# Exponential buffers and GpSimd's order in block-sparse attention: seven buffers for four, a computed order of masks and additions, and two more row sums moved from TensorE to GpSimd

## The chip, the cores and the metric

The kernel runs on one core of a Trainium2 chip. The metric is device time in microseconds (us). Engines are called by their profile names: PE (TensorE matmuls), PEld (its weight loads), ACT (ScalarE), DVE (VectorE), POOL (GpSimd), SP (SyncE, which issues the transfers).

## The reference

Two layers over x of 2 x 2048 tokens by 1024, all float32. The change lies in the attention of the first:

```
x = x + layernorm(attention(layernorm(x)))        # 32 query heads, 8 key groups, head dimension 32
x = x + layernorm(ffn(layernorm(x)))              # dense base + top-2 of 8 low-rank experts

scores = q @ k.T / 32
scores = where(mask, scores, -max)                # query block i sees key block j (64 tokens each) iff j <= i
probs  = softmax(scores)                          #   and (i - j < 16 or (j + 1) % 8 == 0), causal inside a block
ctx    = probs @ v
```

## The kernel before, in words

Three program blocks run one after the other: `project` (q, k, v), `attend`, and `finish` (division by the softmax sums, dense layer, norms, experts). The change is in `attend`, from about 640 to 2280 us of the profiled span.

**Units and rounds.** Attention is cut into 64 units: 16 rounds, one per batch and key group, of four units each, one per 512 queries. I call the four kinds of unit u0 to u3, by how far back their keys reach. A unit treats four query heads at once.

**Slots.** A unit's keys come in 128-key tiles. `PLAN` says which tiles share an exponential buffer (128 x 4 heads x 512 queries) and in which order; one buffer filled is a slot. u0 to u3 have 3, 7, 9 and 10 slots, 29 in a round, 464 in all. I write slot 3.8 for the slot of u3 that has number 8, counted from 0. Each slot has a role: TAKEN (one of the unit's first two, which POOL adds to each other), POOLED (POOL adds it onto `total`), or WEIGHED (PE sums it over the keys, by matmuls against `ones`).

**What each engine does for slot k.** PE computes the scores of slot k+1 for four heads (L1157, three PSUM buffers `ps_s`), between them chunks of the row maxima of later units (L1125, L1134, L1136, reduced by DVE). Then it multiplies slot k's exponentials by v (`weigh_v`, L1177). A WEIGHED slot's exponentials are also multiplied by `ones` (`sum_slot`, L1186), and once per unit POOL's `total` of the unit before is (`sum_total`, L1186). ACT takes the exponentials of slot k+1 (L1034) from PSUM into a buffer, once PE and POOL are done with what the buffer held; before the change there are four buffers, used in turn. POOL sets masked entries to zero (`fix`, L942 causal, 128 wide in every head; L947 the edge of the 16-block window, 64 or 128 wide), adds buffers onto `total` (L960, L974), and for 32 weight-splitting jobs subtracts the high part (`split_low`, L928). Those jobs run beside attention: ACT makes the high part right after the exponentials of slot 2 of every u1 and u3 (`split_high`, L1022).

**Order.** Every engine's order is fixed in the program. PE waits in front of `weigh_v` for the slot's masks. POOL takes its instructions strictly one after another, so a mask waits for whatever was written ahead of it. Before the change POOL's loop, at slot k, writes the additions of slot k, then the masks of slot k+1, then `add_first_two`, then `split_low`.

**The end of the stage.** The last unit is a u3. After `sum_total` of it, ACT copies the sums, then runs `context.high`; POOL runs `context.low` (L556), and PE starts the first dense product with it (L581). `context` owns the tiles `ctx_t` and `inv`, filled by SP in the last unit, and `ctx_hi` and `ctx_lo`.

Of the kernel before, what the change touches and what calls it, by code (L numbers as in the profile page):

```python
# [24 lines left out]
F32 = mybir.dt.float32  # L25
# [469 lines left out]
class Context:  # L495
# [4 lines left out]
    def __init__(self, nc, ctx, o_in, sum_in, inv_dram, wd):  # L500
        sb = lambda name, shape: ctx.enter_context(nc.sbuf_tensor(name, shape, F32))
        sem = lambda name: ctx.enter_context(nc.semaphore(name))
        self.o_in, self.inv_dram = o_in, inv_dram
        self.o = [sb(f"ctx_t{i}", [P, KC, P]) for i in range(2)]
        self.inv = [sb(f"inv{i}", [P, KC, P]) for i in range(2)]
# [6 lines left out]
        self.wd = wd  # L512
        self.hi, self.lo = (ctx.enter_context(nc.sbuf_tensor(f"ctx_{k}", [P, KC, P], F32R)) for k in ("hi", "lo"))
        self.ps_d = ctx.enter_context(nc.psum_tensor("ps_d", [P, HID], F32))
# [84 lines left out]
def place_maxima(phases, chunks):  # L599
# [46 lines left out]
    [((8,), TAKEN), ((4,), TAKEN), ((7,), POOLED), ((5,), WEIGHED), ((3,), POOLED), ((6,), WEIGHED),  # L646
     ((9, 0), POOLED), ((10, 1), WEIGHED), ((11, 2), POOLED)],
    [((12,), TAKEN), ((11,), TAKEN), ((7,), POOLED), ((8,), WEIGHED), ((9,), POOLED), ((10,), WEIGHED),
# [23 lines left out]

def attend(nc, masks, ident, q_hi, q_lo, k_hi, k_lo, v_in, o_out, sum_out, w_dense, w_all, wd, wa, context):
# [16 lines left out]
    def keys_of(piece, role):  # L690

        key, start, mid, end, at = piece
        return slice(P // 2 if mid == start and role == WEIGHED else 0, P)

    def is_fixed(w, piece, role):
        key, start, mid, end, at = piece
        return key >= (w % UPB) * TPG or end > mid and keys_of(piece, role).start == 0
# [3 lines left out]
    adds, added_by = 0, []  # L701
    for gs, (w, pieces, role) in enumerate(slots):
        if role == TAKEN:
            if gs == phase0[w]:
                adds += 1 if slots[gs + 1][1][0][1] == 0 else 2
        elif role == POOLED:
            adds += len(pieces)
        added_by.append(adds)
# [5 lines left out]
    with ExitStack() as ctx:  # L714
# [9 lines left out]
        probs = [sb(f"probs{i}", [P, QPG, TG]) for i in range(4)]  # L724
# [81 lines left out]
        def _(sp):  # L806
# [65 lines left out]
            for k, w in enumerate(unit_of):  # L872
# [4 lines left out]
                if i == 1:  # L877
# [37 lines left out]
        def _(pool):  # L915
# [14 lines left out]
            def fix(gs):  # L930
# [5 lines left out]
                for piece in pieces:  # L936
# [3 lines left out]
                    if key >= (w % UPB) * TPG:  # L940
                        p = probs[gs % 4][:, :, at:at + P]
# [3 lines left out]
                    else:  # L945
                        p = probs[gs % 4][:, :, at + mid - start:at + end - start]
# [4 lines left out]
            def add_first_two(gs):  # L951

                w = slots[gs][0]
                into = total[w % 2]
                start = slots[gs + 1][1][0][1]
                if w >= 2:
                    pool.wait_ge(weighed, phase0[w - 1] + 2)
                pool.wait_ge(exp_done, (gs + 2) * QPG)
                pool.wait_ge(fix_done, fix0[gs + 2])
                pool.tensor_tensor(into[:, :, start:TG], probs[gs % 4][:, :, start:TG],  # L960
                                   probs[(gs + 1) % 4][:, :, start:TG], ALU.add).then_inc(added, 1)
                if start > 0:
                    pool.tensor_copy(into[:, :, 0:start], probs[gs % 4][:, :, 0:start]).then_inc(added, 1)

            def add(gs, n):

                w, pieces, _ = slots[gs]
                _, start, _, end, at = pieces[n]
                into = total[w % 2][:, :, start:end]
                if n == 0:  # L970
                    pool.wait_ge(exp_done, (gs + 1) * QPG)
                    pool.wait_ge(fix_done, fix0[gs + 1])
                pool.wait_ge(added, added_by[gs - 1] + n)
                pool.tensor_tensor(into, into, probs[gs % 4][:, :, at:at + end - start], ALU.add).then_inc(added, 1)  # L974

            fix(0)
            for k, (w, pieces, role) in enumerate(slots):
                parts = len(pieces) if role == POOLED else 0
                before = parts - 1 if w % UPB < 2 and parts > 1 else parts
# [4 lines left out]
                for n in range(before, parts):  # L984
                    add(k, n)
# [7 lines left out]
        def _(act):  # L993
# [30 lines left out]
            def exponents(gs, h):  # L1024
                w, pieces, _ = slots[gs]
                if gs >= 4 and h == 0:

                    act.wait_ge(weighed, gs - 3)
                    if slots[gs - 4][2] != WEIGHED:
                        act.wait_ge(added, added_by[gs - 4])  # L1030
# [3 lines left out]
                act.activation(probs[gs % 4][:, h, cols], ps_s[tile % 3][:, cols], ACT.Exp).then_inc(exp_done, 1)  # L1034
# [73 lines left out]
        def _(pe):  # L1108
# [52 lines left out]
            def weigh_v(gs):  # L1161
# [11 lines left out]
                for piece in pieces:  # L1173
                    key, start, mid, end, at = piece
                    keys = keys_of(piece, role)
                    for h in range(QPG):
                        mm = pe.matmul(ps_o[h * HD:(h + 1) * HD, start:end], v_sb[w // UPB % 2][keys, key, :],  # L1177
                                       probs[gs % 4][keys, h, at:at + end - start], start=(gs == phase0[w]),
# [15 lines left out]
            def sum_slot(gs):  # L1194
                w, pieces, role = slots[gs]
                for piece in pieces:
# [3 lines left out]
                    mm = weigh_ones(probs[gs % 4], keys_of(piece, role), start, end, at, not summed[w], False)  # L1200
# [481 lines left out]
```

## Time and profile before

| | us |
|---|---|
| median of 3 runs | 3176.08 (3176.05 to 3176.95) |
| the profiled execution, its time | 3174.21 |
| its span, first to last instruction | 3172.2 |
| busy in the span: PE, DVE, POOL, ACT | 3067.4, 2028.6, 1703.2, 1329.5 |
| mean granted TensorE clock | 0.983 of full speed |

The span is 2.0 us shorter than the execution's own time, which is 1.9 us under the median. Busy time counts an engine's instructions from start to end; times in the rows are from the span's start.

### The profile page before, as it was taken

The numbers are of one execution on the slowest core, as the hardware profiler recorded it, in microseconds if no ns is written. First come the engines' busy times: TensorE is split into PE (matmuls) and PEld (weight loads), VectorE is DVE, ScalarE is ACT, GpSimd is POOL, SyncE is SP. The second block draws the span as 40 slices with busy tenths as digits, with TensorE's granted clock in tenths as the row PEclk, the third lists the DMA queues.
The fourth block names the chain that finished last, engine by engine and source line by source line (L and its number), as shares of the span: only waits on it lengthen the run. The fifth ranks groups of instructions, "written<-read, shape, count | busy, mean of one in ns | idle before, by whom it ended". The sixth has DMA issues, their size and how long they took to land. (4 is left out here: it accounts for less than half of the span.)

```text
span 3172.2 us, 50811 instructions
## 1 busy us (share of the span) xinstructions
PE 3067.4 (97%) x18656; PEld 2166.8 (68%) x18656; DVE 2028.6 (64%) x4894; ACT 1329.5 (42%) x2535; POOL 1703.2 (54%) x1043
## 2 busy tenths in 40 slices
PE   6999999799999999999999999999789999999997
PEld 5888888655555555555555555555479999999996
DVE  7766776476666666676666766676255555555554
ACT  3222222146666666666666666666411111111111
POOL 2222222258888888888888888888612222222221
PEclk9999999889999999999999999999999999999998
DMA  5333332422212322223212322221163333222231
GB/s 179 124 113 122 121 128 74 119 59 74 62 45 70 82 58 59 63 70 81 60 39 73 79 69 57 55 69 53 51 207 80 80 80 80 80 80 80 80 80 40
DMA packets 213896, 259.85 MB, mean 82 GB/s; under 512 B 48144, under 2 KB 131472, under 8 KB 213648
## 3 DMA queue, kind: packets, MB, share of 16 engines
q1 hardware_dynamic: 213648, 256.61, 28.5%
q8 instruction: 148, 2.42, 0.3%
q14 instruction: 100, 0.82, 0.1%
HBM read 165.78 MB, written 90.24 MB: 81 GB/s over the span
## 5 line engine op out<-in xcount | busy, mean ns | idle before, releaser
L1034 ACT ACTIVATE probs<-ps_s 128x512 f32<-128x512 f32 (+2 forms) x1856 | 945.2, 577 | 505.0 <-PE ps_s L1157 474.7
L974 POOL TENSOR_TENSOR total<-total,probs 128x2048 f32<-128x2048 f32 (+6 forms) x288 | 810.1, 2813 | 29.1 <-POOL total L960 3.0
L1157 PE MATMUL ps_s<-qp,kp 97*128 97x512 f32 (+3 forms) x2368 | 758.6, 365 | 7.9 <-DMA qp<-max_row 4.5
L1157 PEld LDWEIGHTS ps_s<-qp,kp 97*128 97x128 f32 x2368 | 426.6, 191 | 284.2 <-ACT probs L1034 146.1
L1080 DVE CUSTOM_DVE_ANT_0 masked<-ps_d,mask_diag 128x512 bf16<-128x512 f32 (+3 forms) x686 | 432.4, 636 | 189.6 <-PE ps_d L1125 174.4
L1125 PE MATMUL ps_d<-kp,qp 96*128 96x512 f32 (+3 forms) x1196 | 470.7, 400 | 18.0 <-DMA ident_sb<-ident_dram 15.9
L1177 PE MATMUL ps_o<-probs,v_a 128*32 128x512 f32 (+7 forms) x4736 | 474.1, 492 | 11.6 <-POOL probs L947 5.8
L1084 DVE TENSOR_REDUCE part_max<-ps_d 128x1 f32<-128x512 f32 (+1 forms) x510 | 316.6, 621 | 147.6 <-PE ps_d L1125 145.2
L1383 POOL TENSOR_TENSOR rstd<-var_eps,minus_half_f 128x1 f32<-128x1 f32 x96 | 52.8, 550 | 552.2 <-DVE var_eps L1455 552.2
L324 POOL TENSOR_TENSOR swapped<-swapped,cos_sin 128x512 f32<-128x512 f32 x80 | 128.9, 1611 | 352.1 <-DVE swapped L413 352.1
L960 POOL TENSOR_TENSOR total<-probs 128x1536 f32<-128x1536 f32 (+1 forms) x64 | 275.0, 4297 | 42.1 <-ACT probs L1034 39.4
L1125 PEld LDWEIGHTS ps_d<-kp,qp 96*128 96x128 f32 x1196 | 229.6, 193 | 99.3 <-DVE part_max L1080 36.4
L942 POOL TENSOR_SCALAR_AFFINE_SELECT probs<-probs 128x512 f32<-128x512 f32 x256 | 161.6, 637 | 234.0 <-ACT probs L1034 234.0
L1080 DVE CUSTOM_DVE_ANT_0 masked<-ps_m,mask_diag 128x512 bf16<-128x512 f32 (+3 forms) x338 | 214.8, 636 | 86.8 <-PE ps_m L1125 84.7
L474 PE MATMUL ps_qk<-xt_hi,wqk_hi 128*128 128x512 f32 x640 | 256.6, 401 | 2.1 <-DVE xt_lo L388 1.4
L474 PE MATMUL ps_qk<-xt_hi,wqk_lo 128*128 128x512 f32 x640 | 254.6, 398 | 0.0
L474 PE MATMUL ps_qk<-xt_lo,wqk_hi 128*128 128x512 f32 x640 | 253.2, 396 | 0.0
L1125 PE MATMUL ps_m<-kp,qp 96*128 96x512 f32 (+3 forms) x596 | 237.9, 399 | 0.8
L364 ACT ACTIVATE raw<-ps_qk,bqk 128x512 f32<-128x512 f32 x80 | 55.0, 688 | 395.0 <-PE ps_qk L474 387.7
L581 PE MATMUL ps_d<-wd_hi,ctx_hi 128*128 128x512 f32 x512 | 207.3, 405 | 10.0 <-DVE a_sb L1467 5.9
L1177 PEld LDWEIGHTS ps_o<-probs,v_a 128*32 128x32 f32 (+1 forms) x4736 | 105.4, 108 | 160.8 <-issue 57.6
L1084 DVE TENSOR_REDUCE part_max<-ps_m 128x1 f32<-128x512 f32 (+3 forms) x258 | 160.2, 621 | 83.0 <-PE ps_m L1125 81.9
(136 smaller groups left out, 5250.2 us busy)
## 6 DMA issues: line engine op xcount, KB each, us to landing
qp<-q_hi SPq DMA_DIRECT2D x128, 256.0 KB, 3.9
xin<-x_dram SPq DMA_DIRECT2D x32, 512.0 KB, 4.2
q_hi<-hi SPq DMA_DIRECT2D x64, 256.0 KB, 2.1
q_lo<-lo SPq DMA_DIRECT2D x64, 256.0 KB, 2.4
qp<-q_lo SPq DMA_DIRECT2D x64, 256.0 KB, 4.7
o_all<-o_sb SPq DMA_DIRECT2D x64, 256.0 KB, 3.8
ctx_t<-o_all SPq DMA_DIRECT2D x32, 512.0 KB, 6.5
inv<-inv_sums SPq DMA_DIRECT2D x128, 128.0 KB, 6.1
```

The costliest lines, as they stand in the source:

```text
L324: pool.tensor_tensor(swapped[r % 2][:], swapped[r % 2][:], cos_sin[j][:, 1, :], ALU.mult).then_inc(sin_done, 1)
L474: mm = pe.matmul(ps_qk[(j * QK_TILES + r) % 4][:], w[:, k, r * P:(r + 1) * P], x_t[j][:, k, :], start=(k == 0 and part == 0), stop=(k == K ...
L581: mm = pe.matmul(bank, parts[x_part][:, k, :], weights[w_part][:, k, cols], start=(j == 0), stop=(last and j == 3 * KC - 1))
L942: pool.affine_select(out=p, in_=p, compare_op=ALU.is_ge, fill=0.0, base=0, pattern=[[0, QPG], [1, P]], channel_multiplier=-1).then_inc(fix ...
L960: pool.tensor_tensor(into[:, :, start:TG], probs[gs % 4][:, :, start:TG], probs[(gs + 1) % 4][:, :, start:TG], ALU.add).then_inc(added, 1)
L974: pool.tensor_tensor(into, into, probs[gs % 4][:, :, at:at + end - start], ALU.add).then_inc(added, 1)
L1034: act.activation(probs[gs % 4][:, h, cols], ps_s[tile % 3][:, cols], ACT.Exp).then_inc(exp_done, 1)
L1080: dve.tensor_tensor_reduce(masked[c // n_seg % 2][:, 0:width], bank[:, 0:width], mask_diag[:, 512 - width:512], 1.0, NEG, ALU.add, ALU.max ...
L1084: dve.reduce_max(part_max[:, h * TPG + tl, seg:seg + 1], bank[:, 0:segments[seg][1]], AX.X).then_inc(reduced, 1)
L1125: pe.matmul(bank[:, 0:width], query(h), k[0:3 * HD, start:start + width], start=True, stop=True).then_inc(chunk_done, 1)
L1157: mm = pe.matmul(ps_s[tile % 3][:, at:at + end - start], kp[w // UPB % 2][0:3 * HD + 1, key * P:(key + 1) * P], qp[w % 4][0:3 * HD + 1, h, ...
L1177: mm = pe.matmul(ps_o[h * HD:(h + 1) * HD, start:end], v_sb[w // UPB % 2][keys, key, :], probs[gs % 4][keys, h, at:at + end - start], star ...
```

## The change

It has five parts. (1) Seven buffers instead of four: the three new ones lie in memory that `context` uses only at the end (`ctx_t` and `inv` make two, numbers 4 and 5; `ctx_hi` and `ctx_lo` one, number 6). A slot takes the buffer that was filled longest ago; the last unit does without 4 and 5, since SP fills them then, and SP waits for their last readers first. (2) The rows of `PLAN` for slots 2.3 and 3.5 are POOLED, not WEIGHED. (3) Additions of more than 256 columns are issued as two halves of two heads each, which wait for the half before last instead of for the whole last one. (4) `place_adds` computes how many of these steps stand ahead of each slot's masks; `split_low` now stands right behind the masks of the slot after its own, wherever the additions are. (5) PE's interleaving rule `burst` sees the two changed roles: after slots 2.3 and 3.5 a score now comes ahead of each chunk, not behind it.

```diff
-    [((8,), TAKEN), ((4,), TAKEN), ((7,), POOLED), ((5,), WEIGHED), ((3,), POOLED), ((6,), WEIGHED),
+    [((8,), TAKEN), ((4,), TAKEN), ((7,), POOLED), ((5,), POOLED), ((3,), POOLED), ((6,), WEIGHED),
...
+def steps_of_sums(slots, phase0):
...
+        if role == TAKEN and gs == phase0[w] + 1:
+            steps += [(gs, "two", heads) for heads in (FIRST_HALF, SECOND_HALF)]
+            if pieces[0][1] > 0:
+                steps.append((gs, "copy", WHOLE))
+        elif role == POOLED:
+            for n, (_, start, _, end, _) in enumerate(pieces):
+                steps += [(gs, n, heads) for heads in ((FIRST_HALF, SECOND_HALF) if end - start > 256 else (WHOLE,))]
...
+def place_adds(slots, phase0, items_in, chunks, steps, added_by, before):
...
+        due = 0 if before[k] is None else added_by[before[k]]
+        if w > 0 and k == phase0[w] + 1:
+            due = max(due, added_by[phase0[w] - 1])
+        while done < len(steps) and steps[done][0] < k:
+            gs, n, heads = steps[done]
+            end = max(now, ready[gs]) + step_time(gs, n, heads)
+            if done >= due and gs > k - 5 and (not masks or end > ready[k] and end + masks > burst - 0.1):
+                break
+            now, done = end, done + 1
...
+    LENT = (4, 5)
+    held = [None] * 7
+        free = [b for b in range(len(held)) if w < UNITS - 1 or b not in LENT]
+        b = min(free, key=lambda b: -1 if held[b] is None else held[b])
...
-        probs = [sb(f"probs{i}", [P, QPG, TG]) for i in range(4)]
+        probs = [sb(f"probs{i}", [P, QPG, TG])[:] for i in range(4)] + context.spare
...
+                        for b in LENT:
+                            sp.wait_ge(weighed, held[b] + 1)
+                            sp.wait_ge(added, added_by[held[b]])
...
+            def add(i):
+                gs, n, heads = adds[i]
...
+                split = i > 0 and WHOLE not in (heads, adds[i - 1][2])
+                pool.wait_ge(exp_done, gs * QPG + heads.stop)
+                pool.wait_ge(fix_done, fix0[gs + 1])
...
+                    pool.wait_ge(added, i - 1 if split else i)
...
-            fix(0)
-            for k, (w, pieces, role) in enumerate(slots):
...
-                for n in range(before):
-                    add(k, n)
-                if k + 1 < NPH:
-                    fix(k + 1)
...
-                if k == phase0[w]:
-                    add_first_two(k)
-                if job_at(k) is not None:
-                    split_low(job_at(k))
+            for k in range(NPH):
+                for i in range(adds_before[k - 1] if k else 0, adds_before[k]):
+                    add(i)
+                fix(k)
+                if k > 0 and job_at(k - 1) is not None:
+                    split_low(job_at(k - 1))
+            for i in range(adds_before[NPH - 1], len(adds)):
+                add(i)
```

What this does to POOL's order is shown at three places. The first is a u1 of an early round, before the change: the last piece of the u0, the two first slots of the u1 added, `split_low` of the job, slot 1.2 added, then the mask of slot 1.4.

```order
L974 TENSOR_TENSOR total<-total,probs 128x4x128 [waits added]
L960 TENSOR_TENSOR total<-probs 128x2048 [waits fix_done,exp_done,weighed]
L928 TENSOR_TENSOR wa_sb_lo<-staged,wa_sb_hi 128x580 [waits w_high]
L974 TENSOR_TENSOR total<-total,probs 128x2048 [waits added,fix_done,exp_done]
L942 AFFINE_SELECT probs<-probs 128x4x128 [waits exp_done]
```

The same place after the change (`ctx_lent` and `ctx_spare` are the new buffers):

```order
L1054 TENSOR_TENSOR total<-total,probs 128x4x128 [waits added,fix_done,exp_done]
L1011 TENSOR_TENSOR wa_sb_lo<-staged,wa_sb_hi 128x580 [waits w_high]
L1046 TENSOR_TENSOR total<-ctx_lent 128x1024 [waits weighed,fix_done,exp_done] x2
L1054 TENSOR_TENSOR total<-total,ctx_spare 128x1024 [waits added,fix_done,exp_done] x2
L1025 AFFINE_SELECT probs<-probs 128x4x128 [waits exp_done]
```

`split_low`, which waits for ACT's high part, has moved from behind the addition of the two first slots to ahead of it; four halves stand between it and the mask of slot 1.4.

The second place is the middle of a round after the change, from the mask of slot 3.0 to the masks of slot 3.8.

```order
L1025 AFFINE_SELECT ctx_lent<-ctx_lent 128x4x128
L1054 TENSOR_TENSOR total<-total,ctx_lent 128x2x320 x2
L1046 TENSOR_TENSOR total<-ctx_lent,ctx_spare 128x1024 x2
L1030 AFFINE_SELECT probs<-probs 128x4x128
L1011 TENSOR_TENSOR wd_lo<-staged,wd_hi 128x512
L1054 TENSOR_TENSOR total<-total,probs 128x1024 x5
L1025 AFFINE_SELECT ctx_lent<-ctx_lent 128x4x128
L1030 AFFINE_SELECT ctx_lent<-ctx_lent 128x4x64
L1054 TENSOR_TENSOR total<-total,probs 128x1024
L1054 TENSOR_TENSOR total<-total,ctx_lent 128x2x384 x2
L1054 TENSOR_TENSOR total<-total,ctx_lent 128x4x64
L1025 AFFINE_SELECT ctx_spare<-ctx_spare 128x4x128
```

Before, two whole additions of 2048 stood between the mask of slot 3.2 and those of 3.6; now five halves do, and a sixth stands behind the masks of 3.6, all ahead of 3.8's.

The third place is the end of the last unit after the change, from the masks of slot 3.8 to `context.low`.

```order
L1025 AFFINE_SELECT probs<-probs 128x4x128 [waits exp_done]
L1030 AFFINE_SELECT probs<-probs 128x4x64
L1054 TENSOR_TENSOR total<-total,probs 128x1024 [waits added,fix_done,exp_done]
L1025 AFFINE_SELECT probs<-probs 128x4x128 [waits exp_done]
L1030 AFFINE_SELECT probs<-probs 128x4x64
L1054 TENSOR_TENSOR total<-total,ctx_spare 128x1024 [waits added,fix_done,exp_done] x2
L1054 TENSOR_TENSOR total<-total,probs 128x2x384 [waits added,fix_done,exp_done] x2
L1054 TENSOR_TENSOR total<-total,probs 128x4x64 [waits added,fix_done,exp_done]
L1054 TENSOR_TENSOR total<-total,probs 128x4x256 [waits added,fix_done,exp_done]
L1054 TENSOR_TENSOR total<-total,probs 128x4x192 [waits added,fix_done,exp_done]
L561 TENSOR_TENSOR ctx_lo<-ctx_lent,ctx_hi 128x1024 [waits ctx_hi_done]
```

Seven additions now stand behind the last masks. Before, none did:

```order
L974 TENSOR_TENSOR total<-total,probs 128x4x256 [waits added,fix_done,exp_done]
L974 TENSOR_TENSOR total<-total,probs 128x4x192 [waits added]
L942 AFFINE_SELECT probs<-probs 128x4x128 [waits exp_done]
L947 AFFINE_SELECT probs<-probs 128x4x64
L556 TENSOR_TENSOR ctx_lo<-ctx_t,ctx_hi 128x1024 [waits ctx_hi_done]
```

## Rows read from the trace of the kernel before

**Rows 1.** Busy time by engine, attention stage (stretch, length, busy, clock, DMA)

```profile
640.00:2300.00 1660.00, 1633.05 (x11400) 915.40 (x11399) 1108.72 (x2989) 1025.24 (x2074) 1349.70 (x786) 0.99 0.25 63
```

**Rows 2.** All waits of PE, 690 to 2230 us (total, times, longest)

```profile
PE ps_o L1177 <- POOL probs L942: 5.5, 30, 0.5
PE ps_o L1177 <- POOL probs L947: 0.6, 2, 0.3
```

**Rows 3.** The longest wait of ACT for POOL, 640 to 2300 us

```profile
ACT probs L1034 <- POOL total L960: 20.3, 14, 1.5
```

**Rows 4.** Timeline of PE: a slot without and a slot with a sum

```profile
1210.15 1.07 PE L1177 MATMUL ps_o<-probs,v_a 128*32 128x512 f32 x8
1211.14 0.50 PE L1157 MATMUL ps_s<-qp,kp 97*128 97x512 f32 x1
...
1213.42 1.06 PE L1177 MATMUL ps_o<-probs,v_a 128*32 128x512 f32 x8
...
1215.28 0.50 PE L1125 MATMUL ps_d<-kp,qp 96*128 96x512 f32 x1
```

**Rows 5.** POOL's additions by shape, 600 to 2350 us (busy, mean ns, idle before)

```profile
L974 POOL TENSOR_TENSOR total<-total,probs 128x2048 f32<-128x2048 f32 x80 | 367.5, 4594 | 8.0 <-POOL total L960 3.0 <-POOL total L974 2.8
...
L974 POOL TENSOR_TENSOR total<-total,probs 128x1024 f32<-128x1024 f32 x48 | 114.3, 2381 | 7.0 <-issue 0.4
L974 POOL TENSOR_TENSOR total<-total,probs 128x512 f32<-128x512 f32 x48 | 61.7, 1285 | 2.3
...
L974 POOL TENSOR_TENSOR total<-total,probs 128x768 f32<-128x768 f32 x16 | 29.3, 1832 | 1.3
L974 POOL TENSOR_TENSOR total<-total,probs 128x256 f32<-128x256 f32 x32 | 23.3, 728 | 2.5
```

**Rows 6.** Timeline of POOL in a u1: `split_low`, slot 1.2, mask of 1.4

```profile
1386.52 1.44 POOL L928 TENSOR_TENSOR wa_sb_lo<-staged,wa_sb_hi 128x580 fp32r<-128x580 f32 x1
1387.91 4.60 POOL L974 TENSOR_TENSOR total<-total,probs 128x2048 f32<-128x2048 f32 x1
1392.45 0.64 POOL L942 TENSOR_SCALAR_AFFINE_SELECT probs<-probs 128x512 f32<-128x512 f32 x1
```

**Rows 7.** Timeline of ACT, same round: `split_high`; exponentials of slot 2.7

```profile
1384.34 0.69 ACT L1022 ACTIVATE wa_sb_hi<-staged 128x580 fp32r<-128x580 f32 x1
...
1425.10 1.89 ACT L1034 ACTIVATE probs<-ps_s 128x448 f32<-128x448 f32 x4
```

**Rows 8.** Timeline of PE, same round: `weigh_v` of slots 1.4, 3.8, 3.9

```profile
1395.20 0.85 PE L1177 MATMUL ps_o<-probs,v_a 128*32 128x384 f32 x8
...
1464.87 0.96 PE L1177 MATMUL ps_o<-probs,v_a 128*32 128x256 f32 x16
...
1468.04 0.96 PE L1177 MATMUL ps_o<-probs,v_a 128*32 128x128 f32 x16
```

**Rows 9.** Timeline of POOL, same round: a chained addition, masks of slot 3.6

```profile
1448.59 4.59 POOL L974 TENSOR_TENSOR total<-total,probs 128x2048 f32<-128x2048 f32 x1 [0.17 <-POOL total L974]
1454.44 0.63 POOL L942 TENSOR_SCALAR_AFFINE_SELECT probs<-probs 128x512 f32<-128x512 f32 x1 [1.26 <-ACT probs L1034]
1455.03 0.41 POOL L947 TENSOR_SCALAR_AFFINE_SELECT probs<-probs 128x256 f32<-128x256 f32 x1
```

**Rows 10.** Timeline of POOL, last unit: the last mask

```profile
2273.44 0.41 POOL L947 TENSOR_SCALAR_AFFINE_SELECT probs<-probs 128x256 f32<-128x256 f32 x1
```

**Rows 11.** Timeline of ACT, last unit: exponentials of slots 3.8 and 3.9

```profile
2264.69 1.85 ACT L1034 ACTIVATE probs<-ps_s 128x448 f32<-128x448 f32 x4 [1.52 <-PE ps_s L1157]
2268.44 1.85 ACT L1034 ACTIVATE probs<-ps_s 128x448 f32<-128x448 f32 x4 [1.90 <-PE ps_s L1157]
```

**Rows 12.** Timeline of PE, last unit: `weigh_v` of 3.9, `sum_total`, first dense product

```profile
2273.91 1.72 PE L1177 MATMUL ps_o<-probs,v_a 128*32 128x128 f32 x16 [3.46 <-POOL probs L947]
...
2276.89 1.72 PE L1186 MATMUL ps_sum<-total,ones 128*32 128x512 f32 x8
2282.70 0.80 PE L581 MATMUL ps_d<-wd_hi,ctx_hi 128*128 128x512 f32 x1 [4.09 <-POOL ctx_lo L556]
```

More of the change, by code:

```diff
@@ L670, in phases_of, with keys_of, is_fixed @@
     return phases
+def keys_of(piece, role):
+    key, start, mid, end, at = piece
+    return slice(P // 2 if mid == start and role == WEIGHED else 0, P)
+def is_fixed(w, piece, role):
+    key, start, mid, end, at = piece
+    return key >= (w % UPB) * TPG or end > mid and keys_of(piece, role).start == 0
+WHOLE, FIRST_HALF, SECOND_HALF = slice(0, QPG), slice(0, QPG // 2), slice(QPG // 2, QPG)
+def steps_of_sums(slots, phase0):
+    steps = []
+    for gs, (w, pieces, role) in enumerate(slots):
+        if role == TAKEN and gs == phase0[w] + 1:
[5 more added lines that the diff above has]
+                steps += [(gs, n, heads) for heads in ((FIRST_HALF, SECOND_HALF) if end - start > 256 else (WHOLE,))]
+    return steps
@@ new lines, in place_adds, with chunk_columns, step_time, mask_time @@
+def place_adds(slots, phase0, items_in, chunks, steps, added_by, before):
+    columns = lambda k: sum(end - start for _, start, _, end, _ in slots[k][1]) if k < len(slots) else 0
+    def chunk_columns(w, c):
+        tl, h, seg = chunks[w % UPB][c]
+        return (QPG * BLOCK * edge_blocks(w % UPB) if h is None
+                else max_segments(w % UPB * TPG + tl)[seg][1])
+    def step_time(gs, n, heads):
+        _, pieces, _ = slots[gs]
+        if n == "copy":
+            return 0.6
+        _, start, _, end, _ = pieces[0 if n == "two" else n]
+        return 0.06 + (heads.stop - heads.start) * (end - start) * 0.00222
+    def mask_time(w, piece, role):
+        key, _, mid, end, _ = piece
+        if not is_fixed(w, piece, role):
+            return 0.0
+        return 0.64 if key >= (w % UPB) * TPG else 0.12 + 0.004 * (end - mid)
+    done, counts, now, began, ready = 0, [], 0.0, 0.0, [0.0] * (len(slots) + 1)
+    for k, (w, pieces, role) in enumerate(slots):
+        burst = began + 0.45 + 0.000451 * (QPG * columns(k + 1) + sum(
+            chunk_columns(unit, c) for what, unit, c in items_in[k] if what == "chunk"))
+        masks = sum(mask_time(w, piece, role) for piece in pieces)
+        due = 0 if before[k] is None else added_by[before[k]]
[7 more added lines that the diff above has]
+            now, done = end, done + 1
+        if masks:
+            now = max(now, ready[k]) + masks
+            burst = max(burst, now + 0.1)
+        counts.append(done)
+        passes = (2 if role == WEIGHED else 1) * columns(k) + (TG if w > 0 and k == phase0[w] + 1 else 0)
+        began = burst + 0.11 + 0.00172 * passes
+        ready[k + 1] = max(burst + 0.55, ready[k] + 0.05 + 0.00404 * columns(k + 1))
+    return counts
@@ L688, in attend @@
     chunk0 = [0, *itertools.accumulate(len(CHUNKS[w % UPB]) for w in range(UNITS))]
[L690 to L697, printed above, removed]
+    LENT = (4, 5)
+    held = [None] * 7
+    buffer, before = [], []
+    for gs, (w, _, _) in enumerate(slots):
+        free = [b for b in range(len(held)) if w < UNITS - 1 or b not in LENT]
+        b = min(free, key=lambda b: -1 if held[b] is None else held[b])
+        buffer.append(b)
+        before.append(held[b])
+        held[b] = gs
     fix0 = [0, *itertools.accumulate(sum(is_fixed(w, piece, role) for piece in pieces)
                                     for w, pieces, role in slots)]
[L701 to L708, printed above, removed]
+    adds = steps_of_sums(slots, phase0)
+    added_by = [sum(step[0] <= gs for step in adds) for gs in range(NPH)]
+    for w in range(UNITS):
+        added_by[phase0[w]] = added_by[phase0[w] + 1]
+    adds_before = place_adds(slots, phase0, items_in, CHUNKS, adds, added_by, before)
     items = prelude + [item for phase in items_in for item in phase]
@@ L945, in fix @@
                     else:
-                        p = probs[gs % 4][:, :, at + mid - start:at + end - start]
+                        p = probs[buffer[gs]][:, :, at + mid - start:at + end - start]
                         pool.affine_select(out=p, in_=p, compare_op=ALU.is_ge, fill=0.0, base=-BLOCK,
@@ L949, in fix @@
                                            ).then_inc(fix_done, 1)
-            def add_first_two(gs):
-                w = slots[gs][0]
+            def add(i):
+                gs, n, heads = adds[i]
+                w, pieces, _ = slots[gs]
                 into = total[w % 2]
[L955 to L974, printed above, removed]
-            fix(0)
@@ L1025, in exponents @@
                 w, pieces, _ = slots[gs]
[L1026 to L1030, printed above, removed]
+                if before[gs] is not None and h == 0:
+                    act.wait_ge(weighed, before[gs] + 1)
+                    if slots[before[gs]][2] != WEIGHED:
+                        act.wait_ge(added, added_by[before[gs]])
                 tile = gs * QPG + h
@@ L1199, in sum_slot @@
                         pe.wait_ge(sum_done, w)
-                    mm = weigh_ones(probs[gs % 4], keys_of(piece, role), start, end, at, not summed[w], False)
+                    mm = weigh_ones(probs[buffer[gs]], keys_of(piece, role), start, end, at, not summed[w], False)
                     assert summed[w] or (start, end) == (0, TG)
```

34 lines of the change are left out of this document (24 added, 10 removed).

## The prediction

> **What bounds the kernel now.** I read the busy time by stretch first: in the attention stage PE is busy 1633 of 1660 us and POOL 1350, 81% [rows 1]. The list of PE's waits follows: from 690 to 2230 us PE waits 6.1 us in all, each time for a mask of POOL [rows 2]. So PE's own work is the pace, 99.6% of 1540 us, and POOL is second, never far behind: a mask that comes later than today costs PE its lateness in full. ACT waited for POOL to free a buffer 20.3 us [rows 3], and none of that shows among PE's waits. Last come the timelines, for the price of a sum on PE and for the distance from each of POOL's starting points to the mask that PE needs.
>
> **What the change takes from PE.** A slot without a sum goes from 1210.15 to the next score at 1211.14, 0.99 us; one with a sum from 1213.42 to 1215.28, 1.86 us [rows 4]. A sum costs PE 0.87 us. 32 are removed, two a round: 27.8 us, of which 31 lie ahead of the last unit (27.0 us) and one in it.
>
> **What POOL gets.** Two more additions of 2048 a round, 4.59 us each [rows 5]: 9.2 us a round, 147 us in all, on 1350 us of busy time in a stage that would shrink to 1632 us. That is 92%, against 81% today. The mean still fits; what counts is the places where masks stand behind additions.
>
> A half of 1024 has the duration 2.381 us, two of them more than one 4.594 [rows 5]. A satisfied wait costs little: `split_low` takes 1.44 us, and the addition behind it, three waits and all, starts 1.39 us after it [rows 6], so instructions overlap by about 0.05 and a half costs 2.34 us from start to start. Today a chained addition also loses 0.17 us to its own predecessor [rows 9]; the split saves that. So 4.68 for two halves against 4.76 for a chained whole: splitting itself is nearly free. Bounds for a half: 2.27 (half of 4.54, no fixed cost) and 2.55 (2.381 + 0.17, if its waits are exposed); I take 2.34, as the satisfied wait is the nearest row.
>
> The Trainium skill (Perfetto Trace Analysis, GPSIMD Engine Instruction) says to time GpSimd by start-to-start spacing and not by reported duration. The rows agree: 1.39 against 1.44 us [rows 6].
>
> **First place: slot 1.4.** `split_low` now stands ahead of the addition of the u1's first two slots. It waits for ACT's high part, which ends at 1384.34 + 0.69 = 1385.03 [rows 7]; POOL, with nothing else in its queue that may pass, idles until then and starts at about 1385.1. Then 1.39 for it, four halves 9.36, the mask 0.64, 0.05 to PE: 1396.6. PE wants slot 1.4 at 1395.20 [rows 8]. Today that mask starts at 1392.45 [rows 6]. PE waits 1.4 us per round, and this does not depend on how loaded POOL is elsewhere. In the first round the clock is low and slots are longer, so I count 15: 20.6 us. The wait on `w_high` had cover before, the first-two addition ahead of it; this cover is what the move gives away.
>
> **Second place: slots 3.6 to 3.9.** POOL last idles in front of the mask of slot 2.7, whose exponentials end at 1425.10 + 1.89 = 1426.99 [rows 7]; start 1427.1. From there to the end of 3.8's masks the new order has no instruction that must wait for ACT. Steps from start to start: eight halves of 1024, 18.7; four of 768 at 1.79, 7.2 [rows 5]; two of 640, between the rows of 512 and 768, about 1.52, 3.0; small whole ones (256, 512, 256), 2.6; six masks 128 wide at 0.59 and four 64 wide at 0.36 [rows 9], 5.0; `split_low` 1.4; two exposed waits, 0.3. Sum 38.2: masks ready at 1465.3. PE wants 3.8 at 1464.87 [rows 8], less the 0.87 it saves at slot 3.5: 1464.0. Lateness about 1.3, part of it perhaps already met at 3.6. Then 3.9: PE comes 3.17 us after 3.8 [rows 8], and POOL needs 0.15 + 2.33 + 0.59 + 0.36 = 3.4 (an addition of 1024 stands between): 0.2 more. 1.6 us a round, in rounds 2 to 15: 22 us. The relief is that a wait of PE gives POOL time back only up to the next idle point, so the waits do not add from round to round.
>
> **Old waits.** Of today's 6.1 us [rows 2] about 2 should go, since a copy of 512 no longer stands ahead of a mask of u0. The other edits of attention I cost at nothing: the extra buffers end ACT's wait [rows 3], which PE did not feel; PE's new interleaving puts a score 0.2 us earlier in two slots that feed no mask. If that cover fails, it is 0.2 x 32 = 6 us at most.
>
> **The end of the stage.** In the last unit five buffers are left, and slot 3.9 takes the one of 3.4, whose second half addition stands behind 3.8's masks. Exponentials of 3.8 end at 2264.69 + 1.85 = 2266.54 [rows 11]. Then masks 1.05, half 2.38, 0.1 to ACT, exponentials 1.85, masks 1.05: 2273.0, like today's 2273.85 [rows 10]. But now additions follow: 2 x 2.34 + 2 x 1.79 + (0.17 + 0.73) + (0.17 + 2.38) + (0.17 + 1.83) = 13.7 [rows 5, 9]. `sum_total` starts at 2286.8 instead of 2276.89 [rows 12], 9.9 later; less the sum saved at 3.5, 0.9: +9.0. Nothing covers it: ACT copies the sums ahead of `context.high`, POOL's `context.low` follows, and PE waited 4.09 us for that even today [rows 12]. SP's new waits for buffers 4 and 5 (slots 2.7 and 2.8 of the unit before) end some 14 us after today's loads and have until the sums, about 25 us more: nothing.
>
> **Sum.** -27.0 + 20.6 + 22 - 2 + 9.0 = +22.6, say +23. The profiled execution would take 3174.2 + 23 = 3197; the median stood 1.9 us over it: **3199 us**, 0.7% slower.
>
> **The rivals.**
>
> *The masks are in time.* If a half cost under 2.2 us and ACT's high part came before POOL was ready for it, both waits vanish: -27.8 - 4 + 9 = -23, 3153 us. For it: the mean load of 92%. Against it: POOL idle in front of `w_high` is bound to ACT's program order, and 2.2 lies under every row. It decides for faster once the waits of a round are below about 0.7 us together. 0.08.
>
> *One wait of the two.* With half = 2.27 the first place falls by 0.3 to 1.1 and the second by about 0.8: -27 + 16 + 11 - 2 + 8 = +6, 3182. If one place has no wait at all, -27 + 21 - 2 + 9 = +1, 3177. 0.16.
>
> *POOL becomes the pace.* If every half pays 0.17 + 0.05 for its waits, four of them add 0.9 at the first place and fourteen 3.1 at the second: 15 x 0.9 + 14 x 3.1 = 57 more, 3256 us. Against it: the satisfied waits of [rows 6]. 0.08.
>
> The Trainium skill (GPSIMD Engine Reference, Performance versus the Vector engine) advises against elementwise additions on this engine and measures 4497 ns for one of 2048 where the rows have 4594. By the page's figure the eight halves of the second place would take about 0.4 us less, an estimate that leaves most of the wait.
>
> **How the numbers follow.** 0.68 for the forecast with its own range of 3186 to 3214 (steady part 14 +- 12 by 0.03 us in a half, end 9 +- 3), 0.16, 0.08 and 0.08 as above. The range of 3175 to 3216 takes in the second rival and leaves out the first and third. 0.2% is 6.4 us, about what a measurement of this kernel can tell from no change: faster 0.08, same 0.15 (most of the second rival), slower 0.77.
>
> **What the profile after would show.** PE's sums against `probs` fewer by 256 matmuls; PE's wait for L1025 near 1.4 us once a round in front of slot 1.4, with POOL idle before L1011 for ACT's high part; a wait near 1.3 us for the masks of 3.8 and 0.2 for 3.9; POOL without idle time from 2.7's mask to 3.8's; halves 2.34 us apart; seven additions behind the last masks while PE waits some 10 us. It is wrong if the halves run closer than 2.25, if the first-two addition starts before L1011, or if PE's distance between slots of the same kind grew for another reason.

## The result, and the profile after

The changed kernel takes 3208.4 us (median of 4 runs, 3207.1 to 3209.9), the one before 3176.1 (median of 4 beside them). The ratio is 1.0102 with a 95% interval of 1.0085 to 1.012: slower by 32 us. The profiled execution took 3208.42 us, 34.2 more than that of before, with a span 34.5 longer. The forecast was 3199, which is 23 us slower than before.

First the attention stage in one row, as in [rows 1].

```profile
640.00:2300.00 1660.00, 1601.08 (x11081) 896.64 (x11085) 1108.80 (x2986) 1021.91 (x2069) 1503.69 (x1048) 0.99 0.24 62
```

PE has less to do, as intended. But of these 1660 us it was busy 1601 where it had been busy 1633: nearly all the rest it waited. POOL rose from 1350 to 1504 us, 91%. In [rows 2] PE's waits came to 6.1 us. Now, from 690 to 2250 us (total, times, longest):

```profile
PE ps_o L1252 <- POOL probs L1025: 15.5, 17, 1.3
PE ps_o L1252 <- POOL probs L1030: 11.6, 24, 1.0
PE ps_o L1252 <- POOL ctx_lent L1025: 7.5, 9, 1.3
PE ps_o L1252 <- POOL ctx_lent L1030: 5.9, 12, 0.9
PE ps_o L1252 <- POOL ctx_spare L1025: 3.5, 4, 1.3
PE ps_o L1252 <- POOL ctx_spare L1030: 3.5, 7, 1.2
```

That is 47.5 us, all for masks: L1025 is the diagonal mask, L1030 that of an edge block. The three names are only the buffers.

**First place.** POOL waits in front of `split_low`. All its waits for that (same stretch):

```profile
POOL wa_sb_lo L1011 <- ACT wa_sb_hi L1097: 25.8, 8, 3.2
POOL wd_lo L1011 <- ACT wd_hi L1097: 22.2, 7, 3.2
```

Fifteen of them, 48.0 us: 3.2 us of idle time each, on an engine that is busy 91% of the stage. One round on POOL, the part that [rows 6] show of before, with ACT's and PE's rows of the same moment:

```profile
1392.10 1.42 POOL L1011 TENSOR_TENSOR wa_sb_lo<-staged,wa_sb_hi 128x580 fp32r<-128x580 f32 x1 [3.23 <-ACT wa_sb_hi L1097]
1393.48 4.73 POOL L1046 TENSOR_TENSOR total<-probs,ctx_lent 128x1024 f32<-128x1024 f32 x2
1398.18 4.72 POOL L1054 TENSOR_TENSOR total<-total,ctx_lent 128x1024 f32<-128x1024 f32 x2
1402.86 0.62 POOL L1025 TENSOR_SCALAR_AFFINE_SELECT probs<-probs 128x512 f32<-128x512 f32 x1
```

```profile
1391.34 0.69 ACT L1097 ACTIVATE wa_sb_hi<-staged 128x580 fp32r<-128x580 f32 x1
```

```profile
1403.54 0.85 PE L1252 MATMUL ps_o<-probs,v_a 128*32 128x384 f32 x8 [1.27 <-POOL probs L1025]
```

ACT's high part ends at 1392.03, `split_low` starts 0.07 later, four halves and the mask follow without a gap, and PE starts `weigh_v` of slot 1.4 on the mask's end, 1.27 us late. From ACT's end to PE's start are 11.5 us; the forecast had 11.6. Only eight of the fifteen rounds are like this one. In the other seven the job is 512 wide and not 580, as here in the next round:

```profile
1495.19 1.27 POOL L1011 TENSOR_TENSOR wd_lo<-staged,wd_hi 128x512 fp32r<-128x512 f32 x1 [3.17 <-ACT wd_hi L1097]
```

There `split_low` takes 0.15 us less, and PE waits 1.06 to 1.10 us, against 1.25 to 1.30 in the eight.

**Second place.** POOL from the mask of slot 2.7 to that of 3.8:

```profile
1434.73 0.63 POOL L1025 TENSOR_SCALAR_AFFINE_SELECT probs<-probs 128x512 f32<-128x512 f32 x1 [0.80 <-ACT probs L1109]
...
1452.70 11.77 POOL L1054 TENSOR_TENSOR total<-total,probs 128x1024 f32<-128x1024 f32 x5
...
1471.78 0.73 POOL L1054 TENSOR_TENSOR total<-total,ctx_lent 128x256 f32<-128x256 f32 x1 [0.46 <-ACT probs L1109]
...
1473.06 0.41 POOL L1030 TENSOR_SCALAR_AFFINE_SELECT ctx_spare<-ctx_spare 128x256 f32<-128x256 f32 x1
```

And PE at slots 3.8 and 3.9, as in [rows 8]:

```profile
1473.52 0.96 PE L1252 MATMUL ps_o<-ctx_spare,v_a 128*32 128x256 f32 x16 [1.18 <-POOL ctx_spare L1030]
...
1476.99 0.96 PE L1252 MATMUL ps_o<-probs,v_a 128*32 128x128 f32 x16 [0.22 <-POOL probs L1030]
```

The chain takes 38.7 us (38.2 forecast), five halves in a row 2.35 each, and PE waits 1.18 and 0.22 (1.3 and 0.2 forecast). This round is the slowest of its kind. POOL stood idle 0.46 us ahead of its last small addition, where the other rounds have 0.17; the profile names ACT's exponentials, but why this round alone has it the trace doesn't show. In the other thirteen rounds the chain takes 38.3 to 38.5 us and PE waits 0.90 to 0.95 us for slot 3.8. Already ahead of 3.6 it waits 0.14 to 0.46 us.

All halves of 1024 in one row (600 to 2350 us), to be held against the rows of 2048 and 1024 in [rows 5]:

```profile
L1054 POOL TENSOR_TENSOR total<-total,probs 128x1024 f32<-128x1024 f32 x157 | 371.9, 2386 | 4.4 <-POOL total L1050 1.6 <-POOL total L1054 0.2
```

Their duration is 2.386 us and they stand 2.35 apart. The Trainium skill (Perfetto Trace Analysis, GPSIMD Engine Instruction) says to time GpSimd by start-to-start spacing; the trace agrees: whoever adds durations counts 0.04 us too much for each, 0.3 for the eight halves of the second place.

**In front of slot 1.0.** One wait grew that I had not placed. POOL at the end of a u0, before the change:

```profile
1375.75 0.61 POOL L963 COPY total<-probs 128x512 f32<-128x512 f32 x1
1376.31 1.22 POOL L942 TENSOR_SCALAR_AFFINE_SELECT probs<-probs 128x512 f32<-128x512 f32 x2
```

and after it:

```profile
1382.69 1.23 POOL L1025 TENSOR_SCALAR_AFFINE_SELECT probs<-probs 128x512 f32<-128x512 f32 x2
1383.86 0.62 POOL L1050 COPY total<-probs 128x512 f32<-128x512 f32 x1
1384.65 2.38 POOL L1054 TENSOR_TENSOR total<-total,probs 128x1024 f32<-128x1024 f32 x1 [0.18 <-POOL total L1050]
```

In both kernels the addition of four times 256 follows, and then the mask of slot 1.0. The copy has moved from ahead of the two masks of slot 0.2 to behind them, and so into the way of the mask of 1.0. From the last mask of 0.2 to the end of that of 1.0 POOL took 3.11 us before (1377.53 to 1380.64) and takes 3.70 now (1383.92 to 1387.62).

**The end.** POOL from the last mask, then ACT's last exponentials, then PE ([rows 10 to 12]):

```profile
2297.32 0.41 POOL L1030 TENSOR_SCALAR_AFFINE_SELECT probs<-probs 128x256 f32<-128x256 f32 x1
2297.70 4.67 POOL L1054 TENSOR_TENSOR total<-total,ctx_spare 128x1024 f32<-128x1024 f32 x2
2302.34 3.56 POOL L1054 TENSOR_TENSOR total<-total,probs 128x768 f32<-128x768 f32 x2
...
2306.96 2.34 POOL L1054 TENSOR_TENSOR total<-total,probs 128x1024 f32<-128x1024 f32 x1 [0.17 <-POOL total L1054]
...
2309.46 1.80 POOL L1054 TENSOR_TENSOR total<-total,probs 128x768 f32<-128x768 f32 x1 [0.17 <-POOL total L1054]
```

```profile
2294.72 1.85 ACT L1109 ACTIVATE probs<-ps_s 128x448 f32<-128x448 f32 x4 [3.56 <-POOL total L1054]
```

```profile
2311.32 1.94 PE L1261 MATMUL ps_sum<-total,ones 128*32 128x512 f32 x8 [10.31 <-POOL total L1054]
2317.33 0.80 PE L586 MATMUL ps_d<-wd_hi,ctx_hi 128*128 128x512 f32 x1 [4.08 <-POOL ctx_lo L561]
```

ACT's last exponentials waited 3.56 us for an addition to release their buffer. PE waits 10.31 us for seven additions and then again 4.08 for `context.low`: nothing absorbs the delay. `sum_total` starts 34.4 us later than in [rows 12].

**Where the time went.** I took PE's start of `weigh_v` in each slot of both traces and summed, over rounds 2 to 16, how much the distance from slot to slot changed:

| place | us |
|---|---|
| two sums saved, 0.83 us each, 15 rounds | -25.0 |
| first round | -2.4 |
| wait at slot 1.4 | +18.5 |
| waits at 3.6, 3.8, 3.9 (7.2, 14.3, 4.2) | +25.7 |
| waits at 1.0 (+6.0) and 0.2 (-3.2) | +2.8 |
| slots 1.5 and 1.6 (4.6 of it in one round, at half clock) | +5.2 |
| from the last of these to `sum_total` | +9.8 |
| sum | +34.6 |

Of the first round's 2.4 us, 1.3 lie ahead of its first slot, where no sum was taken away.

### The profile page after: what moved, and what is told of

Its sections match the earlier page's. It is cut to its first block and busy times, and to the rows that moved or that the text cites. A ratio compares the mean times of both kernels' runs of the same rounds, so it can differ in the third digit from the quotient of the medians.

```text
span 3206.7 us, 50954 instructions
## 1 busy us (share of the span) xinstructions
PE 3053.7 (95%) x18400; PEld 2160.2 (67%) x18400; DVE 2029.2 (63%) x4894; ACT 1329.9 (41%) x2535; POOL 1873.0 (58%) x1315
## 5 line engine op out<-in xcount | busy, mean ns | idle before, releaser
L1109 ACT ACTIVATE probs<-ps_s 128x512 f32<-128x512 f32 (+2 forms) x1072 | 545.1, 576 | 312.5 <-PE ps_s L1232 294.7
L1054 POOL TENSOR_TENSOR total<-total,probs 128x1024 f32<-128x1024 f32 (+4 forms) x287 | 567.1, 1992 | 11.0 <-POOL total L1054 5.1
L1109 ACT ACTIVATE ctx_lent<-ps_s 128x512 f32<-128x512 f32 (+2 forms) x520 | 265.3, 579 | 143.2 <-PE ps_s L1232 135.3
L1252 PE MATMUL ps_o<-probs,v_a 128*32 128x512 f32 (+7 forms) x2744 | 274.7, 493 | 28.2 <-POOL probs L1025 15.5
L1054 POOL TENSOR_TENSOR total<-total,ctx_lent 128x1024 f32<-128x1024 f32 (+4 forms) x137 | 268.2, 1971 | 5.5 <-POOL total L1054 2.2
L586 PE MATMUL ps_d<-wd_hi,ctx_lo 128*128 128x512 f32 x512 | 203.7, 398 | 0.0
```

The source lines that it names most:

```text
L586: mm = pe.matmul(bank, parts[x_part][:, k, :], weights[w_part][:, k, cols], start=(j == 0), stop=(last and j == 3 * KC - 1))
L1054: pool.tensor_tensor(into[:, heads, start:end], into[:, heads, start:end], probs[buffer[gs]][:, heads, at:at + end - start], ALU.add).then ...
L1109: act.activation(probs[buffer[gs]][:, h, cols], ps_s[tile % 3][:, cols], ACT.Exp).then_inc(exp_done, 1)
```

## The experiments

Each ratio is to the kernel before, on the same chip in the same minutes. "Changed" is the kernel after the diff. Most expectations weigh an order theory, that PE waits because of where POOL's work stands, against a load theory, that POOL is simply too full.

### `split_low` behind the first-two addition again

```
+late = None
 for k in range(NPH):
     for i in range(...adds_before[k]):
         add(i)
+        if late is not None and i + 1 == both_added[late]:
+            split_low(job_at(late)); late = None
     fix(k)
     if k > 0 and job_at(k - 1) is not None:
-        split_low(job_at(k - 1))
+        if adds_before[k] >= both_added[k - 1]:
+            split_low(job_at(k - 1))
+        else:
+            late = k - 1
```

`both_added` holds, for each unit, how many additions are issued once its first two slots are added.

> The changed kernel with one thing moved: split_low stands behind the two halves that add a unit's first two slots (or where it stood, if they are already behind). POOL's work is the same to the instruction. Order theory: the 1.1 to 1.4 us wait in front of slot 1.4 goes in 15 rounds (18.5 us in the profile after), and with it the half-clock stretch that followed one of them (4.7 us), so 3208 - 18 to - 24 = 3184 to 3190. Load theory (POOL at 92% of the stage is simply too full, and where its work stands matters little): 3203 to 3208, the wait turns up at the next mask.

3185.2 us, ratio 1.004 (1.0025 to 1.0055), against 1.0102. POOL no longer stands idle for ACT's high part:

```profile
1382.42 4.73 POOL L1046 TENSOR_TENSOR total<-probs,ctx_lent 128x1024 f32<-128x1024 f32 x2
1387.11 1.45 POOL L1011 TENSOR_TENSOR wa_sb_lo<-staged,wa_sb_hi 128x580 fp32r<-128x580 f32 x1
```

PE's wait at 1.4 is gone in every round and so is the stretch at half clock. 3.8 (+14.4), 3.9 (+4.3) and 1.0 (+6.1) are as before. This shows the first place with its cause, and that it doesn't feed the second.

### The two buffers summed by PE again, all else of the change kept

```
-((7,), POOLED), ((5,), POOLED)          # u2
+((7,), POOLED), ((5,), WEIGHED)
-((9,), POOLED), ((10,), POOLED)         # u3
+((9,), POOLED), ((10,), WEIGHED)
```

> The changed kernel with slots 2.3 and 3.5 WEIGHED again, as before the change; seven buffers, halves and the computed order stay. PE gets 27.8 us of sums back, POOL loses 147 us of additions. Order theory: the wait in front of 1.4 stays (about 18), those of 3.6 to 3.9 go (about 25 in the profile after), the tail behind the last masks falls from 13.7 to about 9 us: 3208 + 28 - 25 - 5 = 3206, between 3196 and 3210, with PE waiting at 1.4 alone. Load theory: POOL is back at today's 81% and every wait goes: 3208 + 28 - 48 - 10 = 3178 or less.

3199.7 us, ratio 1.0085 (1.007 to 1.0101). PE's waits, 690 to 2230 us:

```profile
PE ps_o L1252 <- POOL probs L1025: 14.5, 16, 1.3
PE ps_o L1252 <- POOL ctx_lent L1025: 7.7, 9, 1.3
PE ps_o L1252 <- POOL ctx_spare L1025: 3.6, 4, 1.3
```

The waits for L1030, and with them the second place, have gone with the two roles, but for one of 0.3 us; those of the first stay. The time is hardly another than with the change whole, and the two intervals overlap: the gain of the two roles (25 us of sums) is eaten by the waits that they themselves cause, and the loss by the reordering stands alone.

### In the last unit three slots summed by PE

```
+for number_in_unit in (5, 6, 8):
+    k = phase0[UNITS - 1] + number_in_unit
+    slots[k] = (*slots[k][:2], WEIGHED)
```

> The changed kernel; in the last unit alone slots 3.5, 3.6 and 3.8 are WEIGHED. PE gets three sums of 0.9 to 1.5 us there, POOL loses five additions of which most stand behind the last masks. Order theory: the 10.3 us that PE waited for sum_total shrink to the few us of what is left, sum_total starts 8 to 11 us earlier: 3197 to 3201. Rival (PE's own extra sums and the slow clock at the end eat it): 3204 to 3208.

3191.9 us, ratio 1.0059 (1.0042 to 1.0075). `sum_total` (window 2255 to 2320) starts 10.4 us earlier than in the changed kernel:

```profile
2300.94 1.04 PE L1264 MATMUL ps_sum<-total,ones 128*32 128x512 f32 x8
```

Its wait for `total` is 0.8 us instead of 10.31. The ratios differ by 0.0043, 14 us, which agrees with the 10 of the trace within the intervals: the end is a cost of its own, and nothing later absorbs it.

### In the kernel before, `split_low` ahead of the first-two addition

```
-if k == phase0[w]:
+if k == phase0[w] and not has_job:
     add_first_two(k)
 if job_at(k) is not None:
     split_low(job_at(k))
+    add_first_two(k - 1)
```

> The kernel before the change with one thing moved the other way: in units that have a job, split_low stands ahead of add_first_two, as in the changed kernel. Same work, four buffers, whole additions. Order theory: POOL idles for ACT's high part and is late at slot 1.4 by about 1.3 us and in u3 by up to 1; with four buffers ACT waits too: 3176 + 20 to + 45 = 3196 to 3221. Load theory (81% of POOL leaves enough room): 3176 to 3180.

3245.4 us, ratio 1.023 (1.0215 to 1.0245): a miss in size, every theory had less. The cost isn't at 1.4 alone. PE's longest waits, then ACT's (690 to 2230 us):

```profile
PE ps_s L1159 <- ACT probs L1036: 38.1, 29, 1.6
```

```profile
ACT probs L1036 <- POOL total L960: 66.5, 29, 2.6
```

PE's waits for masks stay short here, 0.4 us at most. With four buffers a late first-two addition holds back a buffer, so ACT, and then PE's scores, in slots 1.3 (+17 us), 1.4 (+8), 3.3 (+31) and 3.4 (+16). This kernel also ran at half clock for 51 us, 15 stretches of 3.4, most of them right behind one of those waits. The same edit with seven buffers was to tell whether the buffers are the difference.

### Seven buffers alone, and with that move

The edits are the changed kernel's buffers put into the kernel before (`probs[buffer[gs]]`, waits on `before[gs]`), and the diff just shown on top of them.

> The kernel before with seven buffers in place of four and nothing else: its order, whole additions and roles stay. Order theory: ACT's waits for buffers (about 26 us) go and PE, which never felt them, gains nothing: within 0.2% of the kernel before. Rival (PE's score waits or the last unit gain or lose by it): 0.3% or more either way.

> The run with split_low ahead of add_first_two in the old order, now with seven buffers. With four it took 72 us more than the kernel before, most of it in slots 1.3 and 3.3, where ACT waited for the buffer of the late first-two addition, and not at the masks. If so, seven buffers take that away and leave the masks' lateness: 20 to 35 us over the kernel before, ratio 1.006 to 1.011. If the lateness itself is the price, 1.02 or more again.

Alone: 3175.1 us, ratio 1.0 (0.9991 to 1.0008). ACT's wait for buffers goes down from 26.3 us (the 20.3 of [rows 3], and 6.0 behind other additions) to 5.5, and PE gains nothing, since none of it had reached PE. With the move: 3203.6 us, ratio 1.0089 (1.0076 to 1.0103), by the ratios some 45 us less than with four buffers. What is left is 29.5 us of waits for masks (L960 is the diagonal mask in this kernel), the largest line:

```profile
PE ps_o L1197 <- POOL probs L960: 11.3, 20, 1.3
```

Slot 1.4 is late by 17.8 us in all, 3.9 by 8.5, and slots 3.6 to 3.9 of the last unit by 3.8 together, in a kernel without a table and without halves: with seven buffers the move of `split_low` alone gives the first place. The buffers are worth nothing until POOL's additions come late, and then some 45 us.

### The versions that should win

Both keep the change with `split_low` behind and the last unit's end on PE; the second also leaves 3.5 to PE (`((10,), WEIGHED)` in u3), so that only 2.3 goes to POOL.

> The changed kernel with split_low behind the first-two addition and 3.5, 3.6 and 3.8 WEIGHED in the last unit; both slots of every other round stay POOLED. If the costs of the two places add up (low_behind took 0.62% off, the tail 0.43%), the ratio to the kernel before is 1.0102 - 0.0062 - 0.0043 = 0.9997, between 0.998 and 1.002. What is left against combo is the lateness at 3.6 to 3.9. If the one only hid the other, 1.003 or more.

> The changed kernel with three edits: split_low behind the first-two addition, slot 3.5 WEIGHED again (slot 2.3 stays POOLED), and 3.6 and 3.8 WEIGHED in the last unit. Order theory: 2.3's sum is a gain that costs nothing, since its addition stands ahead of a point where POOL idles, while 3.5's two halves stood in the chain that made 3.6 to 3.9 late by more than the 0.83 us they saved. -12.5 for 2.3 in 15 rounds, +2 to +3 for the waits at 0.2 and 1.0, -3 at the end: 12 to 15 us under the kernel before, ratio 0.995 to 0.9965. Load theory: POOL at about 86% keeps a part of the waits, 0.998 to 1.002.

The first: 3173.3 us, ratio 0.9995 (0.9985 to 1.0004); the two costs taken away add up, and without the first place and the end the change is worth nothing. The second: 3157.7 us, ratio 0.9945 (0.9932 to 0.9957), faster than both kernels. Its stage in one row, what PE waits for (690 to 2250 us), and `sum_total` (window 2255 to 2320):

```profile
640.00:2300.00 1660.00, 1632.37 (x11357) 921.17 (x11357) 1121.88 (x3008) 1028.32 (x2077) 1441.96 (x1022) 0.99 0.26 66
```

```profile
PE ps_o L1263 <- POOL probs L1028: 4.7, 8, 0.8
PE ps_o L1263 <- POOL ctx_lent L1028: 2.8, 5, 0.6
PE ps_o L1263 <- POOL ctx_spare L1028: 1.2, 2, 0.6
```

```profile
2263.33 1.04 PE L1272 MATMUL ps_sum<-total,ones 128*32 128x512 f32 x8
```

`sum_total` starts 13.6 us before that of [rows 12]. The waits for masks that are left are all at slot 1.0. The two kernels differ in slot 3.5 alone, and by 16 us. The addition of 3.5 is thus the one that fills POOL's chain to 3.8: the saved sum is the same 0.83 us there, but its price is a wait. At 2.3 the sum is saved and no wait follows.

### The roles without the new order

The kernel before with 2.3 and 3.5 POOLED; and with seven buffers and 2.3 POOLED.

> The kernel before with the two rows of the plan alone changed (2.3 and 3.5 POOLED); four buffers, whole additions, the old order. PE saves 27.8 us of sums. Order theory: the addition of 2.3 (4.75) now stands ahead of the mask of 2.4, which had about 3.2 us of room, less the 0.87 PE saves: 2.4 us late a round, and 3.5's does much the same to 3.6; 3176 - 28 + 16 x (4 to 5) = 3212 to 3228, ratio 1.011 to 1.017. Rival (the new order and buffers are what costs, the roles are pure gain): 0.991 to 0.996.

> The kernel before with seven buffers and slot 2.3 POOLED; the old order, whole additions. It is the role that gained 12.5 us in the combined kernel, without the computed order. Order theory: the mask of 2.4 is about 2.4 us late in every round, the saved 14 us do not make up for it: ratio 1.005 to 1.010. If the gain of 2.3 needs no new order: 0.995 to 0.997.

3302.7 us, ratio 1.0408 (1.0392 to 1.0425), and 3249.6 us, ratio 1.0239 (1.0224 to 1.0255): slower as expected, but about three times as much as I expected. In the old order an addition of 2048 in one piece stands ahead of the mask of 2.4. PE's waits for edge masks (L947 and L965) in the one and the other kernel (690 to 2250 us; in the second the other two buffer names add 14.7 us, 7 times):

```profile
PE ps_o L1177 <- POOL probs L947: 61.4, 38, 2.6
```

```profile
PE ps_o L1195 <- POOL probs L965: 21.1, 9, 2.6
```

A wait of this size has a second price. One of them in PE's timeline, and the two stretches around its end (the clock is the third number from the right):

```profile
1454.15 1.06 PE L1195 MATMUL ps_o<-probs,v_a 128*32 128x512 f32 x8 [2.32 <-POOL probs L965]
```

```profile
1454.00:1456.00 2.00, 1.85 (x12) 0.90 (x13) 0.00 (x0) 0.26 (x1) 1.86 (x2) 0.92 0.03 8
1456.00:1461.00 5.00, 5.00 (x25) 3.37 (x27) 3.07 (x8) 1.91 (x4) 4.55 (x4) 0.50 0.01 2
```

PE then runs at half clock (1.2 GHz): 14 such stretches, 102 us. Slots 2.5 and 2.6, in which they lie, take 50.8 us longer than before, of the 75 us of loss. The kernel with both roles has 19 stretches, 171 us; if half of that is lost there too, an estimate, it is 85 of 129. So in the old kernel the roles cost 129 us. With order, halves and buffers together the one at 2.3 is pure gain, 12.5 us in 15 rounds, and the one at 3.5 costs 16 us more than it saves. The rest of the change does much for them, even though the changed kernel is slower.

### Whole additions

The changed kernel, and the version that wins, with additions in one piece (`for heads in (WHOLE,)`).

> The changed kernel with whole additions in place of halves; the table that orders them is computed anew for these steps. Each chained addition loses 0.17 us to its predecessor again, against about 0.09 for the second start of a half: 0.08 more for some 10 additions in the chain from 2.7 to 3.8, 0.8 us a round; a mask can stand behind 4.6 us instead of 2.3. Halves matter: 10 to 40 us over the changed kernel, ratio to the kernel before 1.013 to 1.023. Halves do not matter: 1.008 to 1.012.

> The combined kernel (split_low behind, 3.5 WEIGHED, the last unit's end on PE) with whole additions. If POOL has room again, the halves are worth little: 0.995 to 0.998 against 0.9945 with halves. If the placing of masks between halves is what lets 2.3 be added by POOL, a mask of u2 is late by 1 to 2 us a round: 1.000 to 1.006.

3432.1 us, ratio 1.0812 (1.0793 to 1.0831), and 3281.7 us, ratio 1.0341 (1.0326 to 1.0357): far more than either theory gave. But they don't isolate the halves. `place_adds` computes another order from the other steps, in which the last addition of a unit comes so late that `sum_total` waits in the middle of the next (here the second kernel):

```profile
PE ps_sum L1272 <- POOL total L1057: 61.6, 14, 4.7
```

The first kernel has 57.3 us of these, and 94.5 us of waits for masks besides, up to 6.4 each. From 690 to 2250 us the changed kernel has no wait for `total`, and the winning one has a single one of 0.8 us. What halves are worth in the same order stays open.

## Why the prediction held, and where it missed

**The gain of PE** was right in kind: 27.0 forecast, 25.0 measured in 15 rounds, with 0.83 us for a sum and not 0.87, and 2.4 in the first round. That this makes 27.4 is in part luck, since 1.3 of the 2.4 have nothing to do with the sums.

**First place** (20.6 forecast, 18.5 measured): right in place, cause and rounds. `split_low` behind the first-two addition takes it away, and `split_low` ahead of it brings it about in the kernel before with seven buffers. In the eight rounds with a job 580 wide slot 1.4 comes 1.31 us later than before on average, against 1.37 forecast. In the seven with one 512 wide it is 1.15: the forecast took one round's `split_low` for all of them, and that is most of the 2.1 us.

**Second place** (22 forecast, 25.7 measured): right in place and cause; the roles put back remove it. The term was undersized by 4 us. Slots 3.6 and 3.8 together came late by 21.5 us where 14 times 1.3, 18.2, was forecast; 7.2 of it was met at 3.6, which the forecast had only as a possible part of 3.8's. Slot 3.9 had 4.2 instead of 3.6. That the chain holds no wait for ACT was true in thirteen rounds of fourteen, going by the profile.

**Old waits** (-2 forecast, +2.8 measured): this step missed, with the wrong sign. At slot 0.2 the waits went, 3.2 us, as I said. But I did not follow the copy to its new place: it now stands ahead of the mask of 1.0, with a wait of 0.18 us behind it. PE waits 0.54 to 0.78 us there in rounds 2 to 16, where it waited 0.17 or 0.18, and slot 1.0 comes 6.0 us later in all. This stays in every kernel with the table and the halves, the winning one as well.

**The end** (9.0 forecast, 9.8 measured): right. The seven additions take 13.6 us from the last mask to `sum_total`, 13.7 forecast; putting three slots on PE gives 10.4 back.

**Not foreseen** was the clock, 4.6 of the +5.2 us at slots 1.5 and 1.6. With 3.7 of the second place, 4.8 of the old waits and 0.8 of the end, less 2.1 of the first place and 0.4 of the gain and the first round, the 5.2 make 12.0; the profiled execution was 11.6 us over the forecast sum of 22.6. No single term accounts for it.

Of the rivals, masks in time and one wait of two fell with the rows of both places, each present in every round of theirs, and POOL as the pace with the halves 2.35 us apart and exposed waits (0.17) only in front of additions that follow their own predecessor. SP's new waits for the lent buffers showed no cost.

## What to carry over

A mean load of 91% says little: what is asked of an in-order engine that sits beside the bound is how long the chain is from the last point where it must wait to each result that the bound engine needs, against when that is wanted. Count both the waits that start such a chain (here one instruction in front of the additions that used to cover it) and what is left behind the last one, where nothing overlaps. An instruction that is moved out of one result's way stands in the next one's: follow it there. Move only those pieces of work whose place has slack: one of two identical moves was free, the other cost more than it saved.

## What was new of the hardware

A single wait can cost more than its length. In the changed kernel one of the fifteen waits at slot 1.4 was followed by 10.2 us at half clock (stretches, clock third from the right; then PE's row between them):

```profile
2015.00:2020.00 5.00, 4.00 (x25) 1.60 (x24) 3.46 (x9) 2.38 (x6) 5.00 (x3) 1.00 0.16 62
2022.00:2024.00 2.00, 2.00 (x9) 1.81 (x9) 0.93 (x3) 0.98 (x2) 1.95 (x2) 0.50 0.02 7
2030.00:2032.00 2.00, 2.00 (x15) 1.30 (x17) 1.59 (x4) 1.40 (x3) 0.75 (x1) 0.85 0.00 0
```

```profile
2020.27 1.46 PE L1252 MATMUL ps_o<-ctx_spare,v_a 128*32 128x384 f32 x8 [1.26 <-POOL ctx_spare L1025]
```

Slots 1.5 and 1.6 of that unit took 4.6 us longer than in the other rounds. The total at half clock between 700 and 2240 us, by kernel: 0 in the one before and in five others, of which one (seven buffers, `split_low` ahead) has waits of 1.3 us at slot 1.4 too; 10.2 in three kernels with such waits, 51 in one with PE waiting up to 1.6 for ACT, 102 to 235 in those with waits of 2.3 us and more, nearly all of which were followed by such a stretch (a few began while the wait still lasted). The Trainium skill (TensorE: Matmul & The Clock Gate, HAM oscillation) counts as lost half of the time at the low clock, which is an estimate of 5.1 us for 10.2; the trace has 4.6. In the kernel with seven buffers and 2.3 POOLED the same estimate is 51.2 us for 102.4, and the trace has 50.8. Why that one wait of fifteen was followed by it and the others not, the traces don't show.
